# Second layer of a two-layer kernel: order of the gate's weights, the fifth mix, and the group normalisation's steps

## The chip, the cores and the metric

The kernel runs on one core of one Trainium2 chip. The time is device microseconds (us) of one execution; the kernel before has a median of 2117.05 us over three runs (2112.25 to 2120.79).

## What is computed

Two layers over 8 sequences of 256 tokens with 512 features, all in float32. The first is an attention layer (self attention, cross attention, feed-forward). The second, which the change concerns, is a recurrent block. Cut to what matters here:

```
xa  = layernorm(x);  sx = shifted(xa) - xa
xxx = tanh((xa + sx * maa_x) @ maa_w1)            # five low-rank mixes
xk, xw, xv, xr, xg = xa + sx * (maa_stack[j] + xxx[j] @ maa_w2[j])   # j = 0..4
w = exp(-exp(time_decay + tanh(xw @ td_w1) @ td_w2))
r, k, v = xr @ Wr.T, xk @ Wk.T, xv @ Wv.T
g = silu(xg @ Wg.T)
for t: out_t = r_t (u * k_t v_t + s);  s = k_t v_t + w_t * s          # 32 heads of 16
og = groupnorm(out) * g;  x1 = x + og @ Wo.T
xc = layernorm(x1); ...  return x1 + sigmoid(xr2 @ Wfr.T) * (square(relu(xk2 @ Wfk.T)) @ Wfv.T)
```

## The kernel before

Everything after about 856 us of the profile is the second layer together with the first layer's feed-forward. It is a pipeline over batches with five stages. In one **round**, stage l normalises batch b's input for the feed-forward, f runs the feed-forward of batch b-1, a makes the mixes and k, w, v, r, g of batch b-2 and begins its scan, s finishes the scan of batch b-3 and does its group normalisation and output projection, and d is the last feed-forward of batch b-4. Rounds are named here by the batch in stage a. Round a=0 has no s and no d, rounds a=1 to a=6 have f, a and s, and round a=7 has neither l nor f. Stage l is missing in rounds a=6 and a=7. A full round lasts about 147 us.

The order on each engine is written out by hand, in the function `body` of each engine; nothing is moved by a planner. Semaphore counts (`Tally`) tie the engines together. These names matter:

- **The a banks.** Stage a has three PSUM banks, which the tiles of the list `TILES["a"]` (L1285) take in turn, so that tile n waits until tile n-3 has been emptied. The end of that list is v, v, r, r, mix4, mix4, g, g, bonus, bonus and a gap. ScalarE empties v and r, VectorE empties mix4, g and bonus. So r's second tile waits for v's first, and bonus' second tile waits until VectorE has taken g's first (L2265).
- **The fifth mix** is `mix4`: 8 small matmuls (L1850), then VectorE multiplies into `mixed` (`shift`, L2109), then GpSimd adds xa (`add_xa`, L1694), then the gate's projection reads it. VectorE comes to `shift(a, 4, k)` only after it has normalised stage l's batch (L2121 to L2133), and that waits for ScalarE's square root (L2326), which ScalarE does after it has issued the four stores of the scan's output (L2372).
- **The gate** is `project_T(a, "g", ...)`, two tiles of 16 matmuls (L1805), from the weights `Wg`. `Wg` lies in the same buffer as `Wv`, so it may be loaded once v's second tile is done.
- **The group normalisation** of stage s: SyncE loads the scan's output `o` (L1615) once its stores have landed, GpSimd adds the bonus `bv` (L1723), TensorE makes the deviation `dev` and the variance `var` (both L1824), and ScalarE squares the deviation (L2522), then takes Ln and Exp of the variance (L2530, L2533), and only after that the gate's Tanh (L2539). ScalarE's order is not touched by the change.
- **SyncE's queue** issues most loads. Between the load of `ws` (L1506) and that of `xr` (L1632) it goes: wait for the scan's stores, load `o`; load `s0`; wait for v's store, load two parts of `vs` (L1501); load `Wg` (L1531).

TensorE's order in a full round around the change is: v, the last sum of the scan (L1865), r, mix4, feed-forward 5 (`ff1`, L1772), dev, gate's first tile, var, gate's second tile, bonus, and then feed-forward again.

Of the kernel before, what the change touches and what calls it, by code (L numbers as in the profile page):

```python
# [10 lines left out]
P = 128  # L11
# [15 lines left out]
MIX_RANK = 32  # L27
# [1183 lines left out]
def recurrent_block(nc, sems, T, keep, x2_dram, x3_dram, out_dram):  # L1211


    with ExitStack() as ctx:
# [6 lines left out]
        def dram(name, *shape):  # L1221
# [4 lines left out]
        k_dram, v_dram, r_dram, g_dram, bv_dram, o_dram = (  # L1226
            dram(n, BATCH, DM, SEQ) for n in ("k_all", "v_all", "r_all", "g_all", "bv_all", "o_all"))
# [13 lines left out]
        maa_w2 = sb("maa_w2", P, 2, DM)  # L1241
# [12 lines left out]
        t1 = sb("t1", P, 2, SEQ)  # L1254
# [16 lines left out]
        o = sb("o", P, CG, SEQ)  # L1271
# [7 lines left out]
        def psum(name):  # L1279
# [5 lines left out]
        TILES = {  # L1285
            "a": [("xaT", "act")] * 2 + [("t1", "act")] + [("mix0", "dve"), ("mix1", "dve")] * 2
            + [("k", "act")] * 2 + [("td1", "act")] + [("mix2", "dve"), ("mix3", "dve")] * 2 + [("td2", "act")] * 2
            + [("v", "act")] * 2 + [("r", "act")] * 2 + [("mix4", "dve")] * 2
            + [("g", "dve")] * 2 + [("bonus", "dve")] * 2 + [None],
            "c": [("dev", "act")] * 2 + [("var", "act")] * 2 + [("wo", "dve")] * 2 + [("xcT", "act")] * 2  # L1290
            + [("kk", "act")] * 2 + [("rr", "act")] * 2 + [("kv", "dve")] * 2,
# [79 lines left out]
        LAST = BATCH - 1  # L1371
# [71 lines left out]
        o_out = Tally(sem("o_out"), 1, 16 * JMOD, by="sp")  # L1443
# [28 lines left out]
        def alone(eng):  # L1472

            eng.nop(nofuse=True)
# [22 lines left out]
        def _(sp):  # L1497
# [28 lines left out]
            def load_shared(name, after=None):  # L1526

                if after:
                    sp.wait_ge(*filled(*after))
                    alone(sp)  # L1530
                sp.dma_start(W[name][:, :, :], T[name].rearrange("(c p) n -> p c n", p=P))\  # L1531
                    .then_inc(shared_in[name].sem, 16)

            def body(t):
# [74 lines left out]
                    load_rows(a, ws, w_dram, w_in)  # L1609
                if s == LAST:  # L1610
                    load_last()
                elif s is not None:
                    sp.wait_ge(o_out.sem, o_out.at(s, 1))
                    alone(sp)
                    sp.dma_start(o[:, :, :], o_dram[s, :, :].rearrange("(c p) t -> p c t", p=P)).then_inc(o_in.sem, 16)  # L1615
                if a is not None:
                    sp.wait_ge(begun.sem, begun.at(a, 0))
                    alone(sp)
                    sp.dma_start(s0[:, :, :].rearrange("p i j -> p (i j)"),
                                 T["enc"][a, 2:2 + HS, :].rearrange("r (q n) -> (r q) n", n=IROWS * HS))\  # L1620
                        .then_inc(s0_in.sem, 16)
                    sp.wait_ge(kwvr_out["v"].sem, kwvr_out["v"].at(a, 1))
                    alone(sp)
                    load_part(a, 0)
                    load_part(a, 1)
                    load_shared("Wg", (a, "v", 1))
                if s is not None and s != LAST:
                    sp.wait_ge(out_out.sem, out_out.at(s, 0))
                    alone(sp)
# [55 lines left out]
        @block.gpsimd  # L1685
        def _(pool):
            nc.gpsimd.memset(maa_w1[:, :, :], 0.0).then_inc(pads_made, 1)
            nc.gpsimd.memset(wT[:, :, 0:1], 0.0)
            xf_made.done(pool, 1)

            def add_xa(a, f):
                pool.wait_ge(*emptied(a, f"mix{f}", 1))
                alone(pool)
                nc.gpsimd.tensor_tensor(mixed[:, f % 2, :, :], mixed[:, f % 2, :, :], xaT[:, :, 1:SEQ + 1], ALU.add)\  # L1694
                    .then_inc(mix_made.sem, 1)

            def body(t):
                l, f, a, s, d = t.stages()

                if f is not None:  # L1700
                    pool.wait_ge(x2_in.sem, x2_in.at(f, 1))
                    alone(pool)
                    if a is not None:
                        pool.wait_ge(a_h.sem, a_h.at(a, 1))
                        alone(pool)
                        pool.wait_ge(x3_out.sem, x3_out.at(a, 1))
                        alone(pool)
                    nc.gpsimd.tensor_tensor(xf[:, :, :], x2[:, :, :], b2_all[:, :, :].to_broadcast([P, TT, DM]), ALU.add)\
                        .then_inc(xf_made.sem, 1)
                if a is not None:  # L1710
                    pool.wait_ge(*emptied(a, "xaT", 1))
                    alone(pool)
                    nc.gpsimd.tensor_tensor(sx[:, :, :], xaT[:, :, 0:SEQ], xaT[:, :, 1:SEQ + 1], ALU.subtract)\
                        .then_inc(sx_made.sem, 1)
                    for f_ in range(4):
                        add_xa(a, f_)
                if a is not None and f is None:
                    add_xa(a, 4)
                if s is not None and s != LAST:
                    for tally in (bv_in, o_in):  # L1720
                        pool.wait_ge(tally.sem, tally.at(s, 1))
                        alone(pool)
                    nc.gpsimd.tensor_tensor(o[:, :, :], o[:, :, :], bv[:, :, :], ALU.add).then_inc(o_made.sem, 1)  # L1723
                if a is not None and f is not None:
                    add_xa(a, 4)
                if s is not None and s != LAST:
                    pool.wait_ge(rstd_made.sem, rstd_made.at(s, 1))
                    alone(pool)
                    nc.gpsimd.tensor_tensor(o[:, :, :], o[:, :, :], sq[:, :, :], ALU.mult).then_inc(y_made.sem, 1)
                    pool.wait_ge(*emptied(s, "xcT", 1))  # L1730
                    alone(pool)
                    nc.gpsimd.tensor_tensor(sx2[:, :, :], xcT[:, :, 0:SEQ], xcT[:, :, 1:SEQ + 1], ALU.subtract)\
                        .then_inc(sx2_made.sem, 1)
            pipeline(pool, body)

        @block.tensor
        def _(pe):
# [180 lines left out]
            def body(t):  # L1918
# [78 lines left out]
                if s is not None and f is not None:  # L1997
                    add_rows(s, 7)
                if a is not None:
                    pe.wait_ge(mix_made.sem, mix_made.at(a, 4))  # L2000
                    project_T(a, "r", W["Wr"], mixed[:, 1, :, :])
                    by_halves(a, "mix4", MIX_RANK, lambda rows, cg: maa_w2[rows, 1, cg * P:(cg + 1) * P],
                              lambda rows: t1[rows, 1, :])
                if s is not None and f is None:
                    add_rows(s, 7)
                if f is not None:
# [2 lines left out]
                def gate(tiles):  # L2009
                    pe.wait_ge(mix_made.sem, mix_made.at(a, 5))  # L2010
                    project_T(a, "g", loaded("Wg", a), mixed[:, 0, :, :], tiles)

                if a is not None and f is None:
                    gate((0,))
                if s == LAST:
                    group_norm_last(s)
# [1 line left out]
                    pe.wait_ge(o_made.sem, o_made.at(s, 1))  # L2018
                    by_group(s, "dev", lambda cg: dev_head[:, :], lambda cg: o[:, cg, :])
                if a is not None:  # L2020
                    gate((0,) if f is not None else (1,))
                if s is not None and s != LAST:
                    pe.wait_ge(sq_made.sem, sq_made.at(s, 1))
                    by_group(s, "var", lambda cg: mean_head[:, :], lambda cg: sq[:, cg, :])
                if a is not None:
                    if f is not None:
                        gate((1,))
                    pe.wait_ge(rk_made.sem, rk_made.at(a, 1))
                    by_group(a, "bonus", lambda cg: u_head[:, cg, :], lambda cg: mixed[:, 1, cg, :])
                if f is not None:  # L2030
# [593 lines left out]
```

## Time and profile before

| | us |
|---|---|
| median of three runs | 2117.05 |
| span of the profiled execution | 2110.4 |
| TensorE busy | 1915.6 (91%) |
| VectorE busy | 1440.4 (68%) |
| ScalarE busy | 867.2 (41%) |
| GpSimd busy | 495.4 (23%) |
| mean granted clock of TensorE | 0.96 of full speed |

The profile is of one execution, and its span is 6.6 us shorter than the median of the runs. PE is TensorE, PEld its weight loads, DVE VectorE, ACT ScalarE, POOL GpSimd, SP SyncE; SPq and ACTq are their queues' issues of transfers. A row of the timeline has the start, the duration, the engine, the line, what it writes and reads, how many instructions were merged, and in brackets how long the engine sat idle before it and what ended that.

### The profile page before, as it was taken

What the parts mean: (1) busy time and instruction counts of PE and PEld (TensorE: products, weight loads), DVE (VectorE), ACT (ScalarE), POOL (GpSimd) and SP (SyncE); (2) the same over time, 40 slices, a digit from 0 to 9 for tenths busy, and PEclk for the clock granted to TensorE, in tenths of its full rate; (3) what the DMA queues carried; (4) which work ended last, traced back from release to release, by engine and by line L of the source; (5) the groups of instructions that cost most, each with busy time, mean ns of one, the idle gap of its engine ahead of it and who ended that gap; (6) DMA issues with size and microseconds to landing.
All of it is one profiled execution on the core that took longest, in us unless ns stands there. A gap on an engine that the chain in (4) does not pass through costs nothing.

```text
span 2110.4 us, 28769 instructions
## 1 busy us (share of the span) xinstructions
PE 1915.6 (91%) x11028; PEld 1308.7 (62%) x11028; DVE 1440.4 (68%) x2437; ACT 867.2 (41%) x2028; POOL 495.4 (23%) x239
## 2 busy tenths in 40 slices
PE   6789999999999999698999999999999999995667
PEld 4566666666666665565666757666666667654433
DVE  3466676766766733148877778779689788787782
ACT  3466666666667735122232332332432332321222
POOL 2233334333333322111212202211212112122100
PEclk9899999999999999899999999999999999998779
DMA  7000000100002012555463654654644535525221
GB/s 211 26 1 26 11 26 11 36 26 11 26 11 76 21 65 80 183 182 191 127 203 127 204 182 147 219 164 156 208 161 154 197 130 186 196 96 166 77 85 55
DMA packets 157536, 235.30 MB, mean 111 GB/s; under 512 B 25352, under 2 KB 73224, under 8 KB 157400
## 3 DMA queue, kind: packets, MB, share of 16 engines
q1 hardware_dynamic: 132024, 212.60, 30.6%
q10 hardware_dynamic: 25376, 20.86, 3.1%
q8 instruction: 88, 1.44, 0.3%
q14 instruction: 48, 0.39, 0.1%
HBM read 191.48 MB, written 41.96 MB: 111 GB/s over the span
## 4 chain that ended last, share of the span: by engine, by line
PE 41%; DVE 7%; issue 4%; DMA 2%; ACT 2%; POOL 2%; ACTq 1%; DVEq 0%; POOLq 0%; SPq 0%
PE b_f_bank L1782 9%; PE b_a_bank L1805 8%; PE b_f_bank L1772 7%; PE b_c_bank L1815 6%; DVE b_ring L2092 3%; PE b_c_bank L1805 3%; PE b_y_bank L1865 2%; DVE b_ring L2081 2%; PE b_a_bank L1838 1%; PE b_a_bank L1944 1%; DMA b_o<-b_o_all 1%; POOL b_mixed L1694 1%; DVE b_ring L2099 1%; DMA b_o_all<-b_osum 1%; PE b_f_bank L1880 1%
## 5 line engine op out<-in xcount | busy, mean ns | idle before, releaser
L409 POOL TENSOR_TENSOR a_prob<-a_prob,a_rowinv 128x1024 f32<-128x1024 f32 x128 | 242.2, 1893 | 505.2 <-DVE a_rowinv L864 505.1
L1096 ACT ACTIVATE a_prob<-a_score,a_low 128x256 f32<-128x256 f32 x512 | 253.6, 498 | 226.8 <-DVE a_low L856 226.8
L2092 DVE TENSOR_TENSOR_SCAN b_ring<-b_ws,b_ring 128x1028 f32<-128x1028 f32 x128 | 312.4, 2481 | 3.0
L1805 PE MATMUL b_a_bank<-b_mixed,b_shared 128*128 128x256 f32 x768 | 191.7, 411 | 53.7 <-issue 49.3
L1772 PE MATMUL b_f_bank<-k_hT_early,k_w_early 128*128 128x256 f32 x896 | 208.1, 386 | 4.1 <-DVE k_enc_early L2187 2.9
L1805 PEld LDWEIGHTS b_a_bank<-b_mixed,b_shared 128*128 128x128 f32 x768 | 159.1, 209 | 83.0 <-issue 56.5
L1782 PE MATMUL b_f_bank<-k_w_early 128*128 128x512 f32 x448 | 200.2, 597 | 0.0
L856 DVE CUSTOM_DVE_ANT_0 a_score<-a_score,a_fill 128x256 f32<-128x256 f32 x512 | 196.7, 449 | 4.8 <-DVE a_score L843 0.3
L1772 PEld LDWEIGHTS b_f_bank<-k_hT_early,k_w_early 128*128 128x128 f32 x896 | 168.3, 191 | 42.8 <-issue 21.9
L2081 DVE TENSOR_TENSOR b_ring<-b_ks,b_vs 128x2048 f32<-128x2048 f32 x64 | 182.2, 2847 | 16.7 <-issue 16.7
L1694 POOL TENSOR_TENSOR b_mixed<-b_mixed,b_xaT 128x1024 f32<-128x1024 f32 x40 | 114.1, 2868 | 331.1 <-DVE b_mixed L2109 331.1
L843 DVE SCALAR_TENSOR_TENSOR a_score<-a_S,a_mask 128x1024 f32<-128x1024 f32 x128 | 150.8, 1220 | 49.1 <-PE a_S L603 49.1
L836 DVE TENSOR_SCALAR a_ctxT<-a_O,a_vec 128x256 f32<-128x256 f32 x64 | 31.0, 484 | 208.5 <-PE a_O L633 208.5
L2099 DVE TENSOR_TENSOR b_ring<-b_ring,b_rs 128x2048 f32<-128x2048 f32 x64 | 153.8, 2404 | 4.3 <-DMA b_rs<-b_r_all 2.1
L1782 PEld LDWEIGHTS b_f_bank<-k_w_early 128*128 128x128 f32 x448 | 83.4, 190 | 98.8 <-issue 98.4
L617 PEld LDWEIGHTS a_S<-k_ident,a_prob 128*128 128x128 f32 x1024 | 122.4, 147 | 30.5 <-issue 15.3
L617 PE MATMUL a_S<-k_ident,a_prob 128*128 128x128 f32 x1024 | 130.0, 283 | 9.9 <-DVE a_score L843 9.9
L1108 ACT ACTIVATE a_probT<-a_S 128x1024 f32<-128x1024 f32 x128 | 128.6, 1007 | 9.9 <-PE a_S L617 9.8
L504 PE MATMUL a_G<-k_hT_early,k_w_early 128*128 128x256 f32 x512 | 119.0, 387 | 4.9 <-ACT k_hT_early L1050 3.6
L2414 ACT ACTIVATE k_w_early<-b_f_bank,k_b_col 128x256 f32<-128x256 f32 x112 | 47.0, 470 | 157.2 <-PE b_f_bank L1772 157.1
L504 PEld LDWEIGHTS a_G<-k_hT_early,k_w_early 128*128 128x128 f32 x512 | 96.8, 194 | 21.4 <-issue 8.8
L2109 DVE SCALAR_TENSOR_TENSOR b_mixed<-b_a_bank,k_vec_b,b_sx 128x256 f32<-128x256 f32 x160 | 66.3, 477 | 50.9 <-PE b_a_bank L1838 25.7
(193 smaller groups left out, 2932.3 us busy)
## 6 DMA issues: line engine op xcount, KB each, us to landing
k_w_early<-in_w_dram SPq DMA_DIRECT2D x64, 1024.0 KB, 5.3
b_vs<-b_v_all SPq DMA_DIRECT2D x32, 512.0 KB, 4.7
b_shared<-in_Wv_dram SPq DMA_DIRECT2D x8, 1024.0 KB, 6.4
b_shared<-in_Wk_dram SPq DMA_DIRECT2D x8, 1024.0 KB, 5.1
b_shared<-in_Wg_dram SPq DMA_DIRECT2D x8, 1024.0 KB, 10.1
b_shared<-in_Wo_dram SPq DMA_DIRECT2D x8, 1024.0 KB, 6.0
b_shared<-in_Wfk_dram SPq DMA_DIRECT2D x8, 1024.0 KB, 5.2
b_shared<-in_Wfv_dram SPq DMA_DIRECT2D x8, 1024.0 KB, 5.2
```

The costliest lines, as they stand in the source:

```text
L409: nc.gpsimd.tensor_tensor(two, two, inv.to_broadcast([P, 2 * TT, SEQ]), ALU.mult)\
L504: last = nc.tensor.matmul(bank[:, m * SEQ:(m + 1) * SEQ], w[:, c, col + m * P:col + (m + 1) * P], actT[:, c, :], start=(c == 0), stop=(c = ...
L617: last = nc.tensor.transpose(S[:, j, k * SEQ + a * P:k * SEQ + (a + 1) * P], prob[:, HPG * (g % 2) + j, a * SEQ + k * P:a * SEQ + (k + 1) ...
L843: last = nc.vector.scalar_tensor_tensor(out=score[:, 2 * pair:2 * pair + 2, :], in0=S[:, 2 * pair:2 * pair + 2, :], scalar=-SCORE_SCALE, i ...
L856: last = nc.vector.tensor_tensor_reduce(sc, sc, fill[:, at, a * SEQ:(a + 1) * SEQ], 1.0, 3.0e38, ALU.add, ALU.min, low[:, HPG * g + j, a:a ...
L1096: last = nc.scalar.activation(prob[:, slot, a * SEQ:(a + 1) * SEQ], score[:, j, a * SEQ:(a + 1) * SEQ], ACT.Exp, bias=low[:, head, a:a + 1 ...
L1772: last = nc.tensor.matmul(bank[:, m * SEQ:(m + 1) * SEQ], w1[:, cg, col_:col_ + P], hTf[:, cg, :], start=(cg == 0), stop=(cg == CG - 1))
L1782: last = nc.tensor.matmul(bank[:, :], f1T(quarter, cg)[:, at * P:(at + 1) * P], w2[:, cg, :], start=(cg == 0), stop=(cg == CG - 1))
L1805: last = nc.tensor.matmul(tile(name, k)[:, m * SEQ:(m + 1) * SEQ], w[:, c, (2 * k + m) * P:(2 * k + m + 1) * P], act[:, c, :], start=(c == ...
L2081: nc.vector.tensor_tensor(slot[:, :, :, 1:SEQ + 1], ks[:, :, :].unsqueeze(1).to_broadcast([P, JCOLS, IROWS, SEQ]), vs[:, u // 2 % 2, u % 2 ...
L2092: last = nc.vector.tensor_tensor_scan(x_, flat(ws[:, :, :]), x_, 0.0, ALU.mult, ALU.add)
L2099: nc.vector.tensor_tensor(x_, x_, rs[:, :, :].unsqueeze(1).to_broadcast([P, JCOLS, IROWS, SEQ]), ALU.mult).then_inc(weighed.sem, 1)
```

## The change

- SyncE: the load of `Wg` goes first after that of `ws`, then `s0`, the two parts of `vs`, and only then the wait for the scan's stores and the load of `o`.
- TensorE: the fifth mix is done before r. The list of the banks is turned accordingly, so that r's second tile now waits for mix4's first tile, which VectorE empties.
- GpSimd: the fifth mix's addition goes ahead of the addition of the bonus.
- TensorE: the gate's first tile goes ahead of dev, and its second ahead of var, in every round; before, the first went ahead of dev only in the round without f.

```diff
@@ TILES["a"]
-            + [("v", "act")] * 2 + [("r", "act")] * 2 + [("mix4", "dve")] * 2
+            + [("v", "act")] * 2 + [("mix4", "dve")] * 2 + [("r", "act")] * 2
@@ SyncE
                 if s == LAST:
                     load_last()
-                elif s is not None:
-                    sp.wait_ge(o_out.sem, o_out.at(s, 1))
-                    alone(sp)
-                    sp.dma_start(o[:, :, :], o_dram[s, :, :].rearrange("(c p) t -> p c t", p=P)).then_inc(o_in.sem, 16)
-                if a is not None:
+                if a is not None:
+                    load_shared("Wg", (a, "v", 1))
                     sp.wait_ge(begun.sem, begun.at(a, 0))
...
                     load_part(a, 0)
                     load_part(a, 1)
-                    load_shared("Wg", (a, "v", 1))
+                if s is not None and s != LAST:
+                    sp.wait_ge(o_out.sem, o_out.at(s, 1))
+                    alone(sp)
+                    sp.dma_start(o[:, :, :], o_dram[s, :, :].rearrange("(c p) t -> p c t", p=P)).then_inc(o_in.sem, 16)
@@ GpSimd
-                if a is not None and f is None:
+                if a is not None:
                     add_xa(a, 4)
...
-                if a is not None and f is not None:
-                    add_xa(a, 4)
@@ TensorE
                 if a is not None:
+                    by_halves(a, "mix4", MIX_RANK, lambda rows, cg: maa_w2[rows, 1, cg * P:(cg + 1) * P],
+                              lambda rows: t1[rows, 1, :])
                     pe.wait_ge(mix_made.sem, mix_made.at(a, 4))
                     project_T(a, "r", W["Wr"], mixed[:, 1, :, :])
-                    by_halves(a, "mix4", MIX_RANK, lambda rows, cg: maa_w2[rows, 1, cg * P:(cg + 1) * P],
-                              lambda rows: t1[rows, 1, :])
...
-                if a is not None and f is None:
+                if a is not None:
                     gate((0,))
...
                 if a is not None:
-                    gate((0,) if f is not None else (1,))
+                    gate((1,))
                 if s is not None and s != LAST:
                     pe.wait_ge(sq_made.sem, sq_made.at(s, 1))
                     by_group(s, "var", lambda cg: mean_head[:, :], lambda cg: sq[:, cg, :])
                 if a is not None:
-                    if f is not None:
-                        gate((1,))
```

## Rows read from the trace of the kernel before

**Rows 1.** The page, part 1: TensorE's busy time over the span.
```profile
PE 1915.6 (91%) x11028; PEld 1308.7 (62%) x11028; DVE 1440.4 (68%) x2437; ACT 867.2 (41%) x2028; POOL 495.4 (23%) x239
```
**Rows 2.** TensorE's waits from 1060 to 1830 us: total, times, longest.
```profile
PE b_a_bank L1805 <- issue: 23.6, 6, 4.4
...
PE b_c_bank L1824 <- POOL b_o L1723: 2.9, 2, 1.4
```
**Rows 3.** Timeline of TensorE, round a=3: start, duration, what, idle before.
```profile
1346.71 7.17 PE L1805 MATMUL b_a_bank<-b_mixed,b_Wr 128*128 128x256 f32 x32
1353.82 1.13 PE L1850 MATMUL b_a_bank<-b_t,b_maa_w 32*128 32x256 f32 x8
...
1360.03 1.99 PE L1824 MATMUL b_c_bank<-b_o,k_dev_head 128*128 128x256 f32 x8 [1.43 <-POOL b_o L1723]
1365.60 3.69 PE L1805 MATMUL b_a_bank<-b_mixed,b_shared 128*128 128x256 f32 x16 [3.58 <-issue]
1369.13 1.89 PE L1824 MATMUL b_c_bank<-b_sq,k_mean_head 128*128 128x256 f32 x8
1370.86 3.62 PE L1805 MATMUL b_a_bank<-b_mixed,b_shared 128*128 128x256 f32 x16
...
1375.95 1.13 PE L1824 MATMUL b_a_bank<-b_mixed,k_u_head 128*128 128x256 f32 x4 [0.62 <-DVE b_gT L2265]
```
**Rows 4.** Timeline of TensorE, the gate's first tile in rounds a=1, 2, 4, 5, 6.
```profile
1068.52 6.16 PE L1805 MATMUL b_a_bank<-b_mixed,b_shared 128*128 128x256 f32 x16 [3.95 <-issue]
...
1217.46 5.08 PE L1805 MATMUL b_a_bank<-b_mixed,b_shared 128*128 128x256 f32 x16 [3.30 <-issue]
...
1511.31 6.62 PE L1805 MATMUL b_a_bank<-b_mixed,b_shared 128*128 128x256 f32 x16 [3.97 <-issue]
...
1660.56 5.38 PE L1805 MATMUL b_a_bank<-b_mixed,b_shared 128*128 128x256 f32 x16 [4.37 <-issue]
...
1808.39 6.56 PE L1805 MATMUL b_a_bank<-b_mixed,b_shared 128*128 128x256 f32 x16 [4.43 <-issue]
```
**Rows 5.** Stage view, a=4's first gate tile: engines' busy, granted clock, DMA share, GB/s.
```profile
1511.30:1517.70 6.40, 6.39 (x16) 5.18 (x17) 6.16 (x3) 0.00 (x0) 0.00 (x0) 0.54 0.71 261
```
**Rows 6.** Timeline of SyncE's queue, round a=3: the load of Wg.
```profile
1354.94 0.55 SPq L1531 DMA_DIRECT2D b_shared<-in_Wg_dram  x1
```
**Rows 7.** The page, part 6: median us from issue to landing, last number.
```profile
b_shared<-in_Wk_dram SPq DMA_DIRECT2D x8, 1024.0 KB, 5.1
b_shared<-in_Wg_dram SPq DMA_DIRECT2D x8, 1024.0 KB, 10.1
```
**Rows 8.** Timeline of ScalarE, round a=3: the issue of the scan's stores.
```profile
1347.57 3.14 ACTq L2372 DMA_DIRECT2D b_o_all<-b_osum  x4
```
**Rows 9.** Timeline of VectorE, round a=3: stage l's last step, then shift.
```profile
1352.63 1.00 DVE L2133 TENSOR_SCALAR b_xa<-k_x_early,b_meanvar,b_rstd 128x512 f32<-128x512 f32 x2
1354.98 1.66 DVE L2109 SCALAR_TENSOR_TENSOR b_mixed<-b_a_bank,k_vec_b,b_sx 128x256 f32<-128x256 f32 x4 [1.35 <-PE b_a_bank L1850]
```
**Rows 10.** Round a=4: start of r on TensorE, and stage l's last step on VectorE.
```profile
1493.47 7.17 PE L1805 MATMUL b_a_bank<-b_mixed,b_Wr 128*128 128x256 f32 x32
...
1498.83 1.00 DVE L2133 TENSOR_SCALAR b_xa<-k_x_early,b_meanvar,b_rstd 128x512 f32<-128x512 f32 x2
```
**Rows 11.** Timeline of TensorE, round a=7: last scan sum, gate's first tile, var.
```profile
1934.11 1.08 PE L1865 MATMUL b_y_bank<-b_ring,k_same_quad 128*32 128x128 f32 x32
1951.91 6.48 PE L1805 MATMUL b_a_bank<-b_mixed,b_shared 128*128 128x256 f32 x16 [16.72 <-issue]
...
1963.41 1.89 PE L1824 MATMUL b_c_bank<-b_sq,k_mean_head 128*128 128x256 f32 x8
```
**Rows 12.** Round a=7: the scan's last step on VectorE, GpSimd's addition of the bonus.
```profile
1930.00 2.29 DVE L2099 TENSOR_TENSOR b_ring<-b_ring,b_rs 128x2048 f32<-128x2048 f32 x1
...
1944.45 2.34 POOL L1723 TENSOR_TENSOR b_o<-b_o,b_bv 128x1024 f32<-128x1024 f32 x1 [5.43 <-DMA b_o<-b_o_all]
```
**Rows 13.** Timeline of TensorE, round a=0: both tiles of the gate.
```profile
935.50 7.14 PE L1805 MATMUL b_a_bank<-b_mixed,b_shared 128*128 128x256 f32 x32 [3.66 <-issue]
```

## The prediction

> **What bounds the kernel now.** I first read the page's part 1: TensorE is busy 91% of the span [rows 1], so that only what stands between its matmuls can be gained. Then the waits of TensorE over the six rounds that have f, a and s together (a=1 to a=6): nearly all is one kind, the gate's first tile, 23.6 us in six waits, and 2.9 us in two waits for the addition of the bonus ahead of dev [rows 2]. Its releaser is "issue", no instruction, so it is a transfer. The order of SyncE's queue tells which one: Wg is issued last, at 1354.94 in round a=3 [rows 6], and lands a median 10.1 us later, while Wk, of the same size in a quieter place, needs 5.1 [rows 7]. 1354.94 plus 10.1 is 1365.0, and the gate begins at 1365.60 [rows 3]. The timeline of one round then shows the rest: r from 1346.71, mix4, dev at 1360.03 after 1.43 of waiting, the gate's first tile after 3.58, var, the second tile, and a wait of 0.62 ahead of bonus' second tile [rows 3]. The other five rounds have the gate's wait too, 3.30 to 4.43 [rows 4].
>
> A wait has a second price, the clock. A gate tile of 16 matmuls lasts 3.62 at full speed [rows 3]. After the wait it lasted 3.69 in a=3, and 6.16, 5.08, 6.62, 5.38 and 6.56 in the others [rows 3, 4]. In a=4 the granted clock was 0.54 over that tile, nearly the lower level of 1.2 GHz instead of 2.4 [rows 5]. The six together are 33.5, less 6 x 3.62 = 21.7: 11.8 us lost, 2.0 a wait.
>
> **Rounds a=1 to a=6: what goes.** Wg may now be issued when v's second tile is done, just before r begins, near 1346 in a=3. Even with 10.1 us to landing it is there at 1356, and the gate is reached only after r and ff1. So the gate's waits go (23.6), dev's too (2.9, since the gate's first tile, 3.6 us, now stands ahead of it), the 0.62 ahead of bonus is counted again below (6 x 0.62 = 3.7), and the clock's 11.8. Sum 42.0 us. Issuing o behind two parts of vs costs nothing that counts: the cover is that dev comes about 5 us later than before, behind a wait for r and the gate's first tile. Without that cover it would be at most the time in which the bytes of the two parts pass, 5.1 us by Wk's load, which has as many [rows 7]. On GpSimd the fifth mix's addition goes first, which only helps the gate; the bonus' addition behind it has the same 5 us of cover.
>
> **What comes: bonus.** This is what is late next. Bonus' second tile has the bank of the gate's first, which VectorE empties after ScalarE's Tanh, and ScalarE does that Tanh behind Ln and Exp of var. That chain is tied to var: 1375.95 less 1369.13 is 6.8 us from var's start to bonus' second tile [rows 3]. Until now the gate's second tile lay between var and bonus and hid 3.5 of these, and 0.6 was left over. The change takes that tile ahead of var, ScalarE's order stays, and so the wait is 0.6 + 3.5 = 4.1 us, six times: 24.6. Queued behind it on TensorE are bonus, ff2 and the scan's next sum, so all of the rest of the round is late by it.
>
> **What comes: r.** With the banks turned, r's second tile waits until VectorE has taken mix4's first. VectorE does that behind stage l's normalisation, which waits for ScalarE's square root behind 3.14 us of issuing the scan's stores, 1347.57 to 1350.71 [rows 8]. In a=3 the normalisation ends at 1353.63, and half of the shift's 1.66 us makes it 1354.5 [rows 9]. TensorE is through mix4 (1.1) and r's first tile (half of 7.17) at 1346.71 + 4.7 = 1351.4 [rows 3]. Wait: 3.1. In a=4 it is 1498.83 + 1.00 + 0.83 = 1500.7 against 1493.47 + 4.7 = 1498.2 [rows 10]: 2.5. I take 2.8 for five rounds, 14.0 us; round a=6 has no stage l and so no wait. Queued behind it are ff1 and the gate; r's store and the step that needs r k are later by 4 us too, which VectorE can bear, as it waits for the Tanh afterwards.
>
> **The clock after the new waits.** No row shows the clock there. The nearest are the gate's: from 0.07 (a=3) to 3.0 us (a=4) [rows 3, 4]. The wait for bonus, 4.1, is as long as theirs, so 2.0 x 6 = 12.0. The wait for r is shorter; the two shortest of the gate's, 3.30 and 3.58, lost 1.5 and 0.1, so I take 1.0 x 5 = 5.0 (bounds 0 and 10).
>
> A rule of the Trainium skill speaks against the change here: TensorE: Matmul & The Clock Gate, section "HAM oscillation — how this bites in real kernels", says that a kernel whose TensorE pauses briefly between groups because of its turning PSUM banks goes on switching between the clocks and pays for it in throughput. Two such pauses a round in place of one and a bit would then cost the full 2.0 each, and this part would be 22 rather than 17 us.
>
> Sum of what comes: 24.6 + 14.0 + 12.0 + 5.0 = 55.6. Net of these six rounds: **+13.6 us**.
>
> **Round a=7.** Nothing of l or f fills TensorE, and the gate waits 16.72 us for Wg, with dev, var and the rest of the round behind it [rows 11]. Now Wg is early, and the chain through o sets the end. r's second tile waits for the shift, which stands behind the scan's last step, ending at 1932.3 [rows 12]; with 0.83 for the shift and some 4 for the tile, the scan's last sum begins near 1937 instead of 1934.1 [rows 11]. The bonus' addition, which ended at 1944.45 + 2.34 = 1946.8 [rows 12], then ends near 1949.8. Dev (1.8), the gate's second tile (3.5) and 2 to 3 for a low clock after an idle stretch put var at about 1957.5 instead of 1963.4 [rows 11]. What follows hangs on var up to the last round: **-5.9 us** (bounds -3 and -10).
>
> **Round a=0.** The gate waited 3.66 for Wg [rows 13]; with it early, bonus comes to wait for VectorE's scan step instead. I take **-0.5** (bounds 0 and -3.7).
>
> **Sum.** 13.6 - 5.9 - 0.5 = +7.2 us. The profiled span of 2110.4 would become 2117.6. The median of the runs is 6.6 above the span, so it is 2117.05 + 7.2 = 2124.3 us.
>
> **Rivals.** *The clock holds* (faster). In a=3 a wait of 3.58 cost 0.07 [rows 3]. If the new waits are all like that one, what comes is 38.6 against 42.0, round a=7 gains 8, and the sum is -3.4 - 8 - 0.5 = -12: 2105. It decides at the matmuls right behind the two new waits: at full clock in over four of five. Against it: five of six like waits lost 1.5 to 3.0. Chance 0.10.
>
> *Crowded stores* (slower still). Wg's megabyte now moves together with v's store and the scan's four stores, before which it lay behind. The doubling of Wg's own time from 5.1 to 10.1 [rows 7] shows what company costs. If ScalarE's issue of the stores takes 2 us longer, stage l's square root, the shift and r's second tile are late by that: 5 x 2 = 10 more, and the clock falls there fully, 5 more. It decides once the issue exceeds about 4 us. Sum +22: 2139. Against it: in a=3 the issue took 3.14 [rows 8] with v's store already under way. Chance 0.20.
>
> The same load is behind another rule of the Trainium skill, DMA: Bandwidth & Descriptors, section "Issuing engines are not separate DMA queues": transfers begun by different engines run on the same 16 DMA engines and interleave. By it this rival has its crowding even though the stores are ScalarE's and the load SyncE's; rows 7 agree in that the load of Wg was doubled.
>
> *It doesn't do what it says*: Wg is still late, as the queue stands at the wait for w's store ahead of it. Then the gate keeps its wait and the new ones come on top, over +20; but the gate is reached 15 us after v. Chance 0.03. What is left, 0.67, is the forecast, whose own range is 2115 to 2133 by the bounds of the clock (5 either way), of round a=7 and of 0.4 us in each wait.
>
> **How the numbers follow.** The 8 in 10 run from 2108 to 2138, which takes in part of both rivals. About 0.5%, 10.6 us, is what a measurement of this kernel can tell from no change: below 2106.5 and above 2127.6. Faster: 0.10 from the clock rival and little else, 0.11. Slower: 0.23 of the rivals and a fifth of the forecast, 0.36. Same: 0.53.
>
> **What would show it.** In the changed kernel's timeline: no wait at the gate's first tile; a wait of 2.5 to 3.1 in the middle of r's 32 matmuls, released by VectorE's shift, in a=1 to a=5 and not in a=6; a wait near 4.1 ahead of bonus' second tile in six rounds, released by L2265; ScalarE's Ln behind the gate's second tile; var of round a=7 some 25 us after the end of the scan's last step rather than 31. I am wrong if bonus waits under 2 us, if r's tile does not wait, or if the matmuls behind the waits run at full clock.

## The result, and the profile after

The changed kernel takes 2138.17 us (four runs, 2134.63 to 2140.66) against 2116.90 for the kernel before: the medians differ by 21.3 us, and the ratio of the runs is 1.0087, 95% interval 1.0070 to 1.0104, which is 15 to 22 us. The forecast of 2124.3 (+7.2) was on the right side and a third of that size, and the time lies 0.2 us above the upper end of the range, nearest to the rival of the crowded stores (2139). The profiled span is 2132.9 us, 22.5 above that of before.

The page, part 1, of the changed kernel. The instructions are the same in number; TensorE is busy 11.7 us longer than in rows 1.

```profile
PE 1927.3 (90%) x11028; PEld 1314.5 (62%) x11028; DVE 1432.3 (67%) x2437; ACT 867.0 (41%) x2028; POOL 492.0 (23%) x239
```

TensorE's waits over the six rounds a=1 to a=6, which answer to rows 2. No wait for "issue" at the gate is left. In its place stand the two waits that were forecast, L1822 for bonus and L1803 for r (the lines have moved by two to four), and 7.3 us for o.

```profile
PE b_a_bank L1822 <- DVE b_gT L2261: 24.4, 6, 4.1
PE b_a_bank L1803 <- DVE b_mixed L2105: 15.1, 5, 3.3
PE b_c_bank L1822 <- POOL b_o L1723: 7.3, 2, 5.5
```

Round a=3 on TensorE, the timeline that answers to rows 3: r's second tile behind 3.32 and slow (5.31, where a tile at full speed takes 3.62), then ff1, both gate tiles and dev without a wait, and bonus' second tile behind 4.07, with the feed-forward after it slow (4.21). Bonus' second tile begins 6.8 us after var, 1389.79 less 1382.97, as in rows 3. The last line is the same feed-forward step in the kernel before.

```profile
1365.74 5.31 PE L1803 MATMUL b_a_bank<-b_mixed,b_Wr 128*128 128x256 f32 x16 [3.32 <-DVE b_mixed L2105]
1370.88 3.62 PE L1770 MATMUL b_f_bank<-k_hT_early,k_w_early 128*128 128x256 f32 x16
1374.34 3.62 PE L1803 MATMUL b_a_bank<-b_mixed,b_shared 128*128 128x256 f32 x16
...
1379.52 3.62 PE L1803 MATMUL b_a_bank<-b_mixed,b_shared 128*128 128x256 f32 x16
1382.97 1.89 PE L1822 MATMUL b_c_bank<-b_sq,k_mean_head 128*128 128x256 f32 x8
...
1389.79 2.07 PE L1822 MATMUL b_a_bank<-b_mixed,k_u_head 128*128 128x256 f32 x4 [4.07 <-DVE b_gT L2261]
1391.66 4.21 PE L1780 MATMUL b_f_bank<-k_w_early 128*128 128x512 f32 x8
```
```profile
1376.92 3.60 PE L1782 MATMUL b_f_bank<-k_w_early 128*128 128x512 f32 x8
```

The stage view from the first k of round a=1 to the t1 matmuls of round a=7, first before and then changed. Its columns are the stretch, its length, busy time of TensorE, its weight loads, VectorE, ScalarE, GpSimd, the granted clock, DMA share and GB/s.

```profile
1011.70:1877.08 865.38, 833.38 (x4488) 573.40 (x4489) 691.76 (x603) 271.19 (x487) 162.40 (x58) 0.98 0.52 171
```
```profile
1013.56:1904.06 890.50, 841.85 (x4488) 579.44 (x4488) 685.73 (x603) 271.24 (x487) 160.51 (x58) 0.97 0.51 167
```

The same 4488 matmuls are busy 8.5 us longer, at a mean granted clock of 0.97 rather than 0.98: that is the clock. The rest of the 25.1 us is waits: 890.50 - 841.85 = 48.7 against 32.0, 16.7 more.

Round a=6 has no wait at r, and there TensorE comes to dev early and waits for o; round a=7 waits 8.12.

```profile
1824.06 3.62 PE L1803 MATMUL b_a_bank<-b_mixed,b_shared 128*128 128x256 f32 x16
1833.19 3.67 PE L1822 MATMUL b_c_bank<-b_o,k_dev_head 128*128 128x256 f32 x8 [5.52 <-POOL b_o L1723]
...
1977.84 3.78 PE L1822 MATMUL b_c_bank<-b_o,k_dev_head 128*128 128x256 f32 x8 [8.12 <-POOL b_o L1723]
...
1985.84 1.89 PE L1822 MATMUL b_c_bank<-b_sq,k_mean_head 128*128 128x256 f32 x8
```

Why o is late is in SyncE's queue and in the transfers. SyncE's timeline of round a=3, changed, which answers to rows 6: Wg is issued at 1356.78, s0 at once behind it, and then SyncE stands from 1357.7 to 1364.4 at the wait for v's store, which ScalarE had issued at 1357.40. The two parts of vs and only then o follow, so that o is issued 8.55 us behind v's store.

```profile
1356.78 0.38 SPq L1531 DMA_DIRECT2D b_shared<-in_Wg_dram  x1
1357.26 0.45 SPq L1616 DMA_DIRECT2D b_s<-in_enc_dram  x1
1364.42 1.17 SPq L1501 DMA_DIRECT2D b_vs<-b_v_all  x2
1365.95 0.38 SPq L1626 DMA_DIRECT2D b_o<-b_o_all  x1
```

In the kernel before, v's store was issued at 1346.48 and o 6.2 us behind it:

```profile
1352.67 0.37 SPq L1615 DMA_DIRECT2D b_o<-b_o_all  x1
```

The transfers of the same 30 us of round a=3, before and changed (the last number is the median from issue to landing). Wg is quicker, and v's store and the scan's four stores, which now have it for company, take about twice as long. O itself takes 5.6 us rather than 3.8.

```profile
b_shared<-in_Wg_dram SPq DMA_DIRECT2D x1, 1024.0 KB, 10.6
...
b_v_all<-b_vT ACTq DMA_DIRECT2D x1, 512.0 KB, 3.9
b_o_all<-b_osum ACTq DMA_DIRECT2D x4, 128.0 KB, 2.6
b_o<-b_o_all SPq DMA_DIRECT2D x1, 512.0 KB, 3.8
```
```profile
b_shared<-in_Wg_dram SPq DMA_DIRECT2D x1, 1024.0 KB, 6.1
...
b_v_all<-b_vT ACTq DMA_DIRECT2D x1, 512.0 KB, 7.0
b_o_all<-b_osum ACTq DMA_DIRECT2D x4, 128.0 KB, 5.2
b_o<-b_o_all SPq DMA_DIRECT2D x1, 512.0 KB, 5.6
```

Where the 22.5 us of span went, by the starts of the same instructions in both traces: the first layer ended 1.6 us earlier, which is no part of the change; round a=0 is 3.4 longer, rounds a=1 to a=6 cost 25.1, round a=7 gains 4.5, and the end is level. The 3.4 of round a=0 come without the change too, in e3 (see round a=0 further down).

### The profile page after: what moved, and what is told of

It reads as the page before. It is cut to its first block, busy times and chain, and to the rows that moved or that the text cites. A ratio compares the mean times of both kernels' runs of the same rounds, so it can differ in the third digit from the quotient of the medians.

```text
span 2132.9 us, 28769 instructions
## 1 busy us (share of the span) xinstructions
PE 1927.3 (90%) x11028; PEld 1314.5 (62%) x11028; DVE 1432.3 (67%) x2437; ACT 867.0 (41%) x2028; POOL 492.0 (23%) x239
## 4 chain that ended last, share of the span: by engine, by line
PE 43%; DVE 8%; DMA 2%; issue 2%; ACT 2%; ACTq 1%; POOL 1%; DVEq 0%; POOLq 0%; SPq 0%
PE b_f_bank L1780 9%; PE b_f_bank L1770 8%; PE b_a_bank L1803 8%; PE b_c_bank L1813 6%; DVE b_ring L2088 4%; PE b_c_bank L1803 2%; PE b_y_bank L1863 2%; DVE b_ring L2077 2%; PE b_a_bank L1836 1%; PE b_c_bank L1822 1%; PE b_a_bank L1942 1%; DMA b_o<-b_o_all 1%; ACTq L2368 1%; DVE b_ring L2095 1%; DMA b_o_all<-b_osum 1%
## 5 line engine op out<-in xcount | busy, mean ns | idle before, releaser
L2088 DVE TENSOR_TENSOR_SCAN b_ring<-b_ws,b_ring 128x1028 f32<-128x1028 f32 x128 | 322.6, 2562 | 3.5 <-ACT b_ring L2351 0.7
L1780 PE MATMUL b_f_bank<-k_w_early 128*128 128x512 f32 x448 | 208.5, 617 | 0.0
L1694 POOL TENSOR_TENSOR b_mixed<-b_mixed,b_xaT 128x1024 f32<-128x1024 f32 x40 | 108.4, 2727 | 429.7 <-DVE b_mixed L2105 429.7
L1803 PE MATMUL b_a_bank<-b_mixed,b_shared 128*128 128x256 f32 x768 | 179.6, 392 | 9.7 <-issue 5.4
L2077 DVE TENSOR_TENSOR b_ring<-b_ks,b_vs 128x2048 f32<-128x2048 f32 x64 | 169.8, 2653 | 4.1 <-DMA b_vs<-b_v_all 4.1
L1803 PEld LDWEIGHTS b_a_bank<-b_mixed,b_shared 128*128 128x128 f32 x768 | 151.8, 198 | 33.4 <-issue 9.8
L617 PE MATMUL a_S<-k_ident,a_prob 128*128 128x128 f32 x1024 | 127.8, 280 | 10.2 <-DVE a_score L843 9.9
L1096 ACT ACTIVATION_READ_ACCUMULATOR a_prob<-a_score,a_low 128x1 f32 x512 | 96.6, 189 | 0.0
```

What stands on the lines that cost most here:

```text
L617: last = nc.tensor.transpose(S[:, j, k * SEQ + a * P:k * SEQ + (a + 1) * P], prob[:, HPG * (g % 2) + j, a * SEQ + k * P:a * SEQ + (k + 1) ...
L1096: last = nc.scalar.activation(prob[:, slot, a * SEQ:(a + 1) * SEQ], score[:, j, a * SEQ:(a + 1) * SEQ], ACT.Exp, bias=low[:, head, a:a + 1 ...
L1780: last = nc.tensor.matmul(bank[:, :], f1T(quarter, cg)[:, at * P:(at + 1) * P], w2[:, cg, :], start=(cg == 0), stop=(cg == CG - 1))
L1803: last = nc.tensor.matmul(tile(name, k)[:, m * SEQ:(m + 1) * SEQ], w[:, c, (2 * k + m) * P:(2 * k + m + 1) * P], act[:, c, :], start=(c == ...
L2077: nc.vector.tensor_tensor(slot[:, :, :, 1:SEQ + 1], ks[:, :, :].unsqueeze(1).to_broadcast([P, JCOLS, IROWS, SEQ]), vs[:, u // 2 % 2, u % 2 ...
L2088: last = nc.vector.tensor_tensor_scan(x_, flat(ws[:, :, :]), x_, 0.0, ALU.mult, ALU.add)
```

## The experiments

Each run has its own kernel before beside it. The last column is the difference of the two medians, the ratio that of the runs. The two can differ by up to 3 us, most for the change itself (1.0087 times is 18 us, the medians say 21.3), so what a run gained or lost against the changed kernel is known to about 3 us.

| run | median us | ratio, 95% interval | difference us |
|---|---|---|---|
| the change | 2138.17 | 1.0087 (1.0070 to 1.0104) | +21.3 |
| e1_queue: SyncE's part alone | 2141.86 | 1.0114 (1.0090 to 1.0138) | +22.4 |
| e2_mix: the fifth mix alone | 2111.71 | 0.9956 (0.9938 to 0.9974) | -7.8 |
| e3_gate: the gate's order alone | 2157.48 | 1.0177 (1.0152 to 1.0201) | +38.0 |
| e4_nomix: the change without the fifth mix ahead of r | 2145.47 | 1.0128 (1.0110 to 1.0146) | +26.0 |
| e9_old_queue: the change without SyncE's part | 2152.40 | 1.0161 (1.0119 to 1.0204) | +32.9 |
| e8_var_first: the change, var ahead of the gate's second tile | 2117.54 | 0.9997 (0.9976 to 1.0019) | -2.0 |
| e5_ff2_first: the change, ff2 ahead of bonus | 2125.96 | 1.0032 (1.0014 to 1.0050) | +6.4 |
| e6_both_fills: e5 with ff1 between r's tiles | 2133.37 | 1.0062 (1.0042 to 1.0083) | +13.8 |
| e12_o_second: the change, o ahead of v's parts | 2130.76 | 1.0049 (1.0030 to 1.0069) | +10.5 |
| e7_wg_then_o: before, Wg alone moved | 2110.40 | 0.9960 (0.9940 to 0.9981) | -8.1 |
| e10_mix_o_wg | 2097.89 | 0.9892 (0.9868 to 0.9917) | -20.6 |
| e11_mix_o_wg_fill | 2085.77 | 0.9839 (0.9824 to 0.9854) | -32.8 |

**The parts one by one.** Theory A is that the loss is the two new waits on TensorE; theory B that it is the crowding by Wg's early load.

The queue alone takes only this of the diff:

```diff
@@ SyncE
+                    load_shared("Wg", (a, "v", 1))
                     sp.wait_ge(begun.sem, begun.at(a, 0))
...
-                    load_shared("Wg", (a, "v", 1))
+                if s is not None and s != LAST:
+                    sp.wait_ge(o_out.sem, o_out.at(s, 1))
+                    alone(sp)
+                    sp.dma_start(o[:, :, :], o_dram[s, :, :].rearrange("(c p) t -> p c t", p=P)).then_inc(o_in.sem, 16)
```

> The kernel before with SyncE's part alone: Wg and v's parts ahead of o; banks, TensorE and GpSimd as before. Theory A (the loss is the two new waits on TensorE, r's second tile and bonus): neither wait is here, the gate's six waits for Wg go, but dev has lost its cover and waits about 4.5 us for o in each full round, so the six rounds stay about level and round a=7 gains 5 to 8: 2105 to 2115 in all. Theory B (the loss is crowding: Wg's early load slows v's store and the scan's stores): most of the loss is here already, 2130 or more.

It lost all 22 us by itself. That is theory B's number, and theory A's 4.5 us of waiting for o was half of what came. TensorE's waits, rounds a=1 to a=6:

```profile
PE b_c_bank L1824 <- POOL b_o L1723: 56.3, 6, 9.8
```

Nine microseconds a round at dev in place of four at the gate. In its round a=3 o took 8.6 us to land, against 3.8 before, and was issued 8.7 us after v's store (1365.66 to 1374.36) rather than 6.2.

```profile
1374.36 0.38 SPq L1626 DMA_DIRECT2D b_o<-b_o_all  x1
```

The fifth mix alone:

```diff
@@ TILES["a"]: v, v, mix4, mix4, r, r, g, g
@@ TensorE: by_halves(a, "mix4", ...) ahead of project_T(a, "r", ...)
@@ GpSimd: add_xa(a, 4) ahead of the bonus' addition, in every round
```

> The kernel before with the fifth mix ahead of r alone (banks, TensorE, and GpSimd's addition ahead of the bonus'); Wg late as before, gate order as before. Theory A: r's second tile waits about 3 us in five rounds, but TensorE would have waited for Wg behind it anyway, so the gate's wait shrinks by as much and only the clock is paid twice: 2117 to 2127. Theory B: nothing is crowded here, 2117.

It was 7.8 us faster, better than either said. The new wait at r cost nothing, as it stands ahead of the same late Wg. The first two groups are r's second tile and the gate:

```profile
PE b_a_bank L1803 <- DVE b_mixed L2107: 13.7, 5, 3.2
PE b_a_bank L1803 <- issue: 9.8, 4, 3.8
```

The gate's 23.6 shrank to 9.8 and dev's 2.9 to 1.0; with 3.7 at bonus the sum is 28.2 against 30.2. The same 4488 matmuls were busy 828.2 us rather than 833.4 in these rounds, which is the other 5 us of the 7.0 that the six rounds gained. So in this kernel the wait at r was covered by one that came later in the round.

The gate's order alone:

```diff
-                if a is not None and f is None:
+                if a is not None:
                     gate((0,))
...
-                    gate((0,) if f is not None else (1,))
+                    gate((1,))
...
-                    if f is not None:
-                        gate((1,))
```

> The kernel before with TensorE's gate order alone (first tile ahead of dev, second ahead of var), Wg late as before. Theory A: dev now stands behind the wait for Wg and var behind both tiles, so var comes 5.2 us later after the gate's first tile than before, and bonus' second tile waits 4.1: some 5.3 us and the clock in each of six rounds, 2150 to 2160. Theory B: nothing is crowded, 2117 to 2125.

2157.48, as theory A worked it out: bonus' six waits of 4.07 are there in a kernel whose queue is untouched, and the gate's wait for Wg now holds up dev and var too.

```profile
PE b_a_bank L1805 <- issue: 32.3, 5, 6.8
PE b_a_bank L1824 <- DVE b_gT L2263: 24.4, 6, 4.1
```

The change without its mix order, and the change without its queue:

> The changed kernel with the fifth mix put back behind r (banks as before); queue, gate order and GpSimd's order as changed. Theory A: r's waits (15 us and about 8 of clock) go, the gate waits about 1 us for the fifth mix's addition, bonus' waits of 4.07 stay: 2105 to 2120, which is 20 to 30 below the changed kernel. Theory B: the crowding is all here, so about 2138 as the changed kernel.

> The changed kernel with SyncE's order as before (o, s0, v's parts, Wg). Theory A: the gate's first tile waits for Wg again and now dev and the second tile stand behind it: slower than the changed kernel, 2145 to 2160, and round a=7 loses its gain. Theory B: with no crowding the loss goes, 2117 to 2125.

The first was to be 20 to 30 us faster than the change and was 5 to 9 slower. Without the wait at r, TensorE only comes to dev earlier and waits for o there, and in every round 1.25 for the fifth mix's addition:

```profile
PE b_a_bank L1822 <- DVE b_gT L2261: 24.4, 6, 4.1
PE b_c_bank L1822 <- POOL b_o L1723: 22.5, 6, 5.2
PE b_a_bank L1803 <- POOL b_mixed L1694: 7.5, 6, 1.3
```

So the 15.1 us at r in the changed kernel are in large part a cover for o. The second, 2152.40, came out as theory A had it. Alone, the three parts give -7.8, +22.4 and +38.0, together +21.3: they don't add. The waits of e2 and e4 show why: each of them hides others.

**Filling and taking away the waits.** First var put back ahead of the gate's second tile, the first tile staying ahead of dev:

```diff
-                if a is not None:
-                    gate((1,))
                 if s is not None and s != LAST:
                     pe.wait_ge(sq_made.sem, sq_made.at(s, 1))
                     by_group(s, "var", ...)
                 if a is not None:
+                    gate((1,))
```

> The changed kernel with var put back ahead of the gate's second tile (the first stays ahead of dev). Theory A: the wait ahead of bonus shrinks from 4.07 to about 0.6, as the tile lies behind var again, and var waits about 1.2 us for ScalarE's squares instead: 2 to 3 us and the clock a round, 15 to 28 below the changed kernel, 2110 to 2123. Theory B: as the changed kernel.

The difference to before fell from +21.3 to -2.0. Bonus waits 0.6 again, and var 1.27 for the squares:

```profile
1378.11 1.97 PE L1822 MATMUL b_c_bank<-b_sq,k_mean_head 128*128 128x256 f32 x8 [1.27 <-ACT b_o L2520]
...
1385.01 1.13 PE L1822 MATMUL b_a_bank<-b_mixed,k_u_head 128*128 128x256 f32 x4 [0.62 <-DVE b_gT L2260]
```

Then the wait was filled instead:

```diff
+                if f is not None:
+                    ff2(t, f, 2)
                 if a is not None:
                     pe.wait_ge(rk_made.sem, rk_made.at(a, 1))
                     by_group(a, "bonus", ...)
-                if f is not None:
-                    ff2(t, f, 2)
```

> The changed kernel with ff2's third tile (3.6 us of matmuls) moved from behind bonus to ahead of it. Theory A: it fills the wait of 4.07 ahead of bonus' second tile, which shrinks to about 0.5 in the six rounds, and the clock there is kept: 24.4 - 3 and some 12 of clock, 30 to 35 below the changed kernel, 2103 to 2110. Theory B: that wait is not the cause, so within 10 of the changed kernel.

It gained 12 to 15 of the 30 expected. Bonus' wait fell to 0.63, but TensorE reached wo (stage s's output projection) before its input, the gated output that VectorE makes at L2275: six new waits of 2.5, 15.1 us in all. That input ends the chain var, Ln, Exp, Tanh, so that filling one wait on the chain opened the next.

```profile
1383.50 1.13 PE L1822 MATMUL b_a_bank<-b_mixed,k_u_head 128*128 128x256 f32 x4 [0.63 <-DVE b_gT L2261]
...
1388.17 4.04 PE L1813 MATMUL b_c_bank<-b_shared,b_o 128*128 128x512 f32 x5 [2.52 <-DVE b_o L2275]
```

With ff1 between r's tiles as well:

```diff
-                    project_T(a, "r", W["Wr"], mixed[:, 1, :, :])
+                    project_T(a, "r", W["Wr"], mixed[:, 1, :, :], (0,))
                 if f is not None:
                     ff1(t, f, 5)
+                if a is not None:
+                    project_T(a, "r", W["Wr"], mixed[:, 1, :, :], (1,))
```

> As the last, and ff1's sixth tile also moved from behind r to between r's two tiles (3.6 us of matmuls into a wait of 3.0). Theory A: r's wait goes too (15 and some 8 of clock), part of it comes back as a wait for o ahead of dev: 10 to 20 below the last, 2088 to 2100. Theory B: little changes.

It was 7 us slower, not faster: r's wait is gone, and o's has grown from the 10.6 us of the last to 26.8.

```profile
PE b_c_bank L1822 <- POOL b_o L1723: 26.8, 6, 5.3
```

That and e4 say the same: behind TensorE's own waits stands o, which SyncE's new order has made late.

**Which half of the queue's change.** Theory C is o's place, behind the wait for v's store and behind v's parts; theory D is Wg's bytes beside the stores.

```diff
+                if a is not None:
+                    load_shared("Wg", (a, "v", 1))
                 if s is not None and s != LAST:
                     sp.wait_ge(o_out.sem, o_out.at(s, 1))
...
                     load_part(a, 1)
-                    load_shared("Wg", (a, "v", 1))
```

> The kernel before with one load moved: Wg ahead of the wait for the scan's stores, then o, s0 and v's parts as before. Against the run of SyncE's part alone (2141.86, dev waits 9.0 to 9.8 us for o) it takes v's store and v's parts from ahead of o, and leaves Wg's load beside the stores. Theory C (o's place behind the wait for v's store and behind v's parts is the cost): dev waits about 3 to 4 us, the six rounds are level, and the last one with a gate gains: 2105 to 2118. Theory D (Wg's bytes beside the stores are the cost): dev waits 7 or more, 2135 or more.

8.1 us faster than before, where o behind v's parts was 22.4 slower, and Wg's bytes lie beside the stores in both. O's place decides between the two, as theory C had it. The stores were as crowded as in the changed kernel, yet in round a=3 o landed in 4.2 and dev waited 3.9 on average:

```profile
b_v_all<-b_vT ACTq DMA_DIRECT2D x1, 512.0 KB, 7.6
b_o_all<-b_osum ACTq DMA_DIRECT2D x4, 128.0 KB, 5.5
...
b_o<-b_o_all SPq DMA_DIRECT2D x1, 512.0 KB, 4.2
```
```profile
PE b_c_bank L1825 <- POOL b_o L1724: 23.5, 6, 4.8
```

But o was not issued earlier for it. In round a=3 of e7 v's store went out at 1349.44 and o 9.05 us behind it, though the wait for v's store was no longer ahead of o; in e1 it was 8.70.

```profile
1358.49 0.37 SPq L1617 DMA_DIRECT2D b_o<-b_o_all  x1
```

The same for all six rounds, a=1 to a=6, from the timelines of ScalarE and SyncE and the times from issue to landing (means), with TensorE's waits at dev (total):

| run | SyncE's order | o's issue behind v's store | o's issue to landing | dev's waits |
|---|---|---|---|---|
| before | o, s0, v's parts, Wg | 5.8 | 3.9 | 2.9 |
| e7 | Wg, o, s0, v's parts | 8.5 | 5.0 | 23.5 |
| e1 | Wg, s0, v's parts, o | 9.1 | 8.5 | 56.3 |
| the change | as e1 | 9.0 | 6.9 | 7.3 |
| e12 | as e7 | 9.0 | 4.3 | 1.7 |

So there are two causes, and each has its size. Wg beside the stores, theory D's part, makes o's issue about 3 us later wherever o stands in the queue: in e7 what stands ahead of o is the wait for the scan's stores, and those land late too (5.5 rather than 2.6). With 1.1 of landing this costs 3.4 us a round at dev, (23.5 - 2.9) / 6, and in e7 the gate's lost wait pays for it. O's place, theory C's part, hardly moves the issue (8.5 to 9.1); it is the two parts of vs going out just ahead of o that lengthen its landing, 5.0 to 8.5, and GpSimd's addition behind it takes 1.3 longer (3.59 rather than 2.34 in a=3; why, no run shows). Together with 0.6 of issue that is 5.5 us a round, (56.3 - 23.5) / 6.

The six rounds of e7 last 866.4 us against 865.4. From round a=7 to the end of the span it is 225.2 against 233.3, and that is the gain.

The same repair in the changed kernel:

> The changed kernel with o's load put back ahead of v's parts: SyncE's order Wg, o, s0, v's parts; everything else as changed. Theory C (o's place in the queue): the waits for o ahead of dev go (7.3 us in two of the six rounds, with clock some 10; 8.1 in round a=7, of which about 4 come back elsewhere), and the two new waits stay: 12 to 18 below the changed kernel, 2120 to 2126, so still not faster than before. Theory D (the bytes beside the stores): within 5 of the changed kernel, 2133 or more.

It took some 8 to 11 us off (by the ratios from 1.0087 to 1.0049, by the medians' differences from +21.3 to +10.5), less than the 12 to 18 expected and more than theory D's 5. The six rounds are as said, 881.2 us against 890.5, but round a=7 kept its wait at dev (8.03), which I had put on o's place; there the wait is o's whole way from the scan's last sum.

```profile
PE b_c_bank L1823 <- POOL b_o L1724: 1.7, 1, 1.7
```

**A version that beats both.** The runs point to this: keep the fifth mix's order, leave the gate's order alone, let nothing stand ahead of o, and put Wg right behind o. SyncE's part of it, against e2:

```diff
@@ SyncE
                     sp.dma_start(o[:, :, :], ...)
                 if a is not None:
+                    load_shared("Wg", (a, "v", 1))
                     sp.wait_ge(begun.sem, begun.at(a, 0))
...
                     load_part(a, 1)
-                    load_shared("Wg", (a, "v", 1))
```

> The fifth mix ahead of r and its addition ahead of the bonus' (2111.71 alone), and SyncE in the order o, Wg, s0, v's parts, so that nothing is ahead of o and Wg goes 2.3 us earlier than before; gate order as before. Both theories: stores and o as before, so dev does not wait; the gate's remaining waits (1.8, 2.2, 1.9 and 3.8 us in four rounds, 3.6 in round a=0) go, round a=7 gains some 4: 8 to 15 below the mix alone, 2097 to 2105. If v's parts, now behind Wg, hold up the scan's first step, it shows as a longer wait of VectorE at L2081 and the gain shrinks.

> As the last, and ff1's sixth tile between r's two tiles. It fills r's wait (about 2.8 us in five rounds, with clock some 19 in all), but TensorE then comes to dev earlier and waits 1 to 2 us for o: 5 to 12 below the last, 2088 to 2098.

2097.89 lies in the range expected, and 2085.77 is 2 us better than the range of 2088 to 2098. O is issued 0.5 us ahead of Wg, and it lands in 3.8 in round a=3 as before. With o in time, filling r's wait with ff1 is worth 12 us, the very edit that lost 7 in e6. In the last kernel TensorE's waits in six rounds are 13.9 us in all, against 30.6 before (the 26.5 of rows 2, 3.7 at bonus and 0.4), and its 4488 matmuls are busy 819.85 us rather than 833.38:

```profile
PE b_c_bank L1822 <- POOL b_o L1723: 7.3, 6, 1.7
PE b_a_bank L1822 <- DVE b_gT L2265: 5.0, 6, 1.6
PE b_f_bank L1770 <- DVE k_enc_early L2187: 1.1, 4, 0.4
PE b_a_bank L1803 <- DVE b_mixed L2109: 0.5, 1, 0.5
```
```profile
1013.67:1848.70 835.03, 819.85 (x4488) 566.11 (x4489) 676.04 (x603) 269.91 (x487) 158.51 (x58) 1.00 0.54 178
```

## Why the prediction was right or wrong

By its own steps, on the span:

| step | forecast us | measured us |
|---|---|---|
| waits that go, a=1 to 6 | 30.2 | 30.2 |
| clock that goes with them | 11.8 | see below |
| new wait at bonus | 24.6 | 24.4 |
| new wait at r | 14.0 | 15.1 |
| dev's wait for o | 0 | 7.3 |
| clock at all new waits | 17.0 | 20.3 |
| round a=0 | -0.5 | +3.4, which e3 has without the change |
| round a=7 | -5.9 | -4.5 |
| sum | +7.2 | +24.0, less 1.6 of the first layer |

The clock's 20.3 is the 11.8 of before plus the 8.5 by which the same matmuls were busy longer. The 16.8 between the sums are 7.3 at dev, 3.9 of round a=0, 3.3 of clock, 1.4 of round a=7, 1.1 at r and -0.2 at bonus.

**The direction and its main mechanism were right.** Bonus' wait was forecast at 4.1 and is 4.07 in all six rounds; it followed from one difference in rows 3, and e8, which takes away only that, brings the kernel back to the level of before. R's wait was forecast at 2.5 to 3.1 and was 2.88 to 3.32, none in a=6.

**The step that failed is "Issuing o behind two parts of vs costs nothing that counts".** Its price for the parts, at most 5.1 us, was about right: e1 against e7 gives 4.1 for issue and landing, 5.5 with the longer addition. What it left out is that Wg, put beside the stores, makes o late wherever it stands: issued 9.0 us behind v's store rather than 5.8. In the changed kernel o's issue and landing together came 6.2 us a round later (9.0 and 6.9 against 5.8 and 3.9), more than the 5 us of cover. Four rounds went without a wait at dev, as r's wait, the slow matmuls behind it and the gate's tile together held dev back by about 8 us. Round a=6 has no wait at r, and there o was late by 5.5; round a=2 waited 1.8. I had written round a=6 down as a saving and had not looked at what its missing wait had covered. With the cover gone, as in e1, dev's waits rose from 2.9 to 56.3 us, and between the two places of o, e1 and e7, lie some 30 us of time.

**The rival of the crowded stores** had the right time, 2139, by luck, as its terms were others. It put 10 us on r's wait and 5 on the clock there, by ScalarE's issue of the stores. That issue rose in a=3 from 3.14 to 3.48, not by 2 us, and r's waits came 1.1 above the forecast. The crowding it named is there, but it worked through the landing of the stores and so through o's issue. E7 has the same crowding and is faster than before. The rule cited with it, from the Trainium skill, DMA: Bandwidth & Descriptors, section "Issuing engines are not separate DMA queues", is that transfers begun by different engines interleave on the same DMA engines. The trace agrees: v's store, begun by ScalarE, went from 3.9 to 7.0 beside SyncE's Wg.

**Clock.** 17 was 3.3 too little, and the term that was too small is the 5.0 at r. After r's waits the 16 matmuls lasted 5.41, 5.41, 5.31, 6.72 and 5.41 rather than 3.62, at a granted clock of 0.55 to 0.69: 10.2 lost in five, the upper bound of 10, where I had gone by the two shortest of the gate's waits. After bonus' waits the second tile and the feed-forward step behind it lost 1.5 to 2.5 each, 10.7 in six, near the 12.0 forecast, and dev lost 1.8 behind its wait in a=6. (These come to more than 20.3, as a total of busy time takes in every other stretch as well.) The rule drawn on there, from the Trainium skill, TensorE: Matmul & The Clock Gate, stands in its section "A second HAM failure mode: psum-queue depth-cycling", the one behind the section that the prediction names. It says that brief idle spells between groups, from cycling through PSUM banks, make the clock go to and fro at a cost in throughput. The trace agrees with it at r, whose wait is one for a bank and cost 2.0 on average, as the prediction worked out by the rule.

**Round a=0** was put at -0.5. The gate's wait (3.66) went and bonus got one of 3.25, as said. But the trace is 3.4 longer there, all of it slow clock: the feed-forward step behind bonus' wait took 4.94 rather than 3.60, and 16 matmuls behind a wait of 2.50, which stands in both kernels, took 5.38 rather than 3.69. E3 shows that this comes without the change. Its round a=0 has the same order on every engine as the kernel before, and yet the gate took 8.83 behind its wait rather than 7.14, and the 16 matmuls 5.38. From v's store to the first k of round a=1 it lasts 94.4 us, the changed kernel 94.2, and the kernel before 90.8. So the kernel before had a good round in this trace, and what decides that, no run shows. First the kernel before, then e3:

```profile
958.40 3.69 PE L1772 MATMUL b_f_bank<-k_hT_early,k_w_early 128*128 128x256 f32 x16 [2.50 <-DVE k_enc_early L2187]
```
```profile
959.32 5.38 PE L1772 MATMUL b_f_bank<-k_hT_early,k_w_early 128*128 128x256 f32 x16 [2.50 <-DVE k_enc_early L2185]
```

**Round a=7**: r's second tile waited 4.04 and took 5.22, so the scan's last sum began 6.0 us after the end of the scan's last step (1964.98 against 1958.98), where I had put 4.7 and before it was 1.8. That is 1.3 of the 1.4 us that the gain fell short.

## What to carry to other kernels

Before a load is moved up in a queue, look at two things. One is what it will then travel beside, and which later loads wait for just those transfers: here Wg beside the stores made o's issue 3 us later. The other is what then goes out ahead of a load that the bounding engine needs: here two parts of vs ahead of o raised its landing from 5.0 to 8.5 us. A wait that stands on the bounding engine ahead of a later one may be free (r's 13.7 us in e2), and filling it then may only open the next (e5, e6). The same filling of r's wait lost 7 us in e6 and gained 12 in e11, where what comes after it, o, was in time. When work is taken from behind the start of a fixed chain on other engines to ahead of it, what it hid at the chain's end comes back as a wait of its size (3.5 us, and bonus' wait from 0.62 to 4.07).

## What was not expected of the hardware

A load of 1 MB begun beside two sets of stores did not share evenly: Wg landed in 6.1 us in round a=3, where Wk, of the same size, needs 5.1 in a quieter place, while v's store of half the size went from 3.9 to 7.0 and the scan's stores of 128 KB from 2.6 to 5.2. And a wait of about 3 us for r cost TensorE 1.7 to 3.1 us of slow clock in five rounds of five, as much as the gate's waits of 3.3 to 4.4 us did (0.1 to 3.0). Two rounds with the same order of work, a=0 of the kernel before and of e3, had the same wait of 2.50 and behind it a granted clock of 1.00 in one (3.69 for 16 matmuls) and of 0.68 in the other (5.38).
